# Causal row maxima: the mask added on VectorE instead of by matmuls

## The edit

The four mask matmuls after each causal row tile are left out. In their place VectorE takes the maximum with an instruction that adds a mask from SBUF to the scores, writes the sum back over the scores in PSUM and gives the maximum of the sum as one column. The mask `hidden` (128 x 512, zero but for -1e30 above the diagonal of its last 128 columns) is made once by GpSimd. The instruction takes one chunk of one row tile; the reductions before took both chunks of a tile, and two tiles of equal width, at once. The full layer's reductions stay as they are.

```diff
+                hidden = wq[:, :]
+                hidden_set = sem("hidden_set")
...
-                                                     k64[half, j % 2, 2 * a + i2, 0:w], start=True, stop=not causal(j))
-                                if causal(j):
-                                    for part in range(2):
-                                        for c in range(KC):
-                                            half = slice(64 * c, 64 * c + 64)
-                                            last = pe.matmul(pb[:, 4 + c, at + w - P:at + w], ident64[half, part, :],
-                                                             mask64[half, part, :], start=False, stop=part == 1)
+                                                     k64[half, j % 2, 2 * a + i2, 0:w], start=True, stop=True)
...
-                            elif len(tiles) == 2 and tiles[0][1] == tiles[1][1]:
-                                dve.tensor_reduce(row_cols[:, :, :, 4 * g + tiles[0][1]],
-                                                  pb[:, 4:6, :].rearrange("p c (b n) -> p c b n", b=2),
-                                                  AX_X, ALU.max).then_inc(row_read, 1)
+                            elif causal(j):
+                                if no == 0:
+                                    dve.wait_ge(hidden_set, 1)
+                                for i2, tt, at in tiles:
+                                    w = P * (tt + 1)
+                                    for c in range(KC):
+                                        seen = pb[:, 4 + c, at:at + w]
+                                        last = dve.tensor_tensor_reduce(
+                                            seen, seen, hidden[:, T - w:T], 1.0, LOWEST,
+                                            ALU.add, ALU.max, row_cols[:, c, i2, 4 * g + tt:4 * g + tt + 1])
+                                last.then_inc(row_read, 1)
                             else:
                                 for i2, tt, at in tiles:
-                                    w = P * (tt + 1) if causal(j) else T
-                                    last = dve.tensor_reduce(row_cols[:, :, i2, 4 * g + tt], pb[:, 4:6, at:at + w],
+                                    last = dve.tensor_reduce(row_cols[:, :, i2, 4 * g + tt], pb[:, 4:6, at:at + T],
                                                              AX_X, ALU.max)
                                 last.then_inc(row_read, 1)
...
+                    pool.memset(hidden, 0.0)
+                    pool.drain()
+                    pool.affine_select(out=hidden[:, T - P:T], in_=hidden[:, T - P:T], compare_op=ALU.is_ge,
+                                       fill=MASKED, base=0, pattern=[[-1, P]], channel_multiplier=1)
+                    pool.drain().then_inc(hidden_set, 1)
```

More of the change, by code:

```diff
@@ L35 @@
 MASKED = -1.0e30
+LOWEST = -3.0e38
 WORK = 18432
```

## The computation

```python
scores = jnp.einsum('bhtd,bhsd->bhts', Qf, Kf) * scale
causal = jnp.tril(jnp.ones((Tx, Tx), dtype=bool))
scores = jnp.where(causal[None, None], scores, jnp.finfo(scores.dtype).min)
attn = jax.nn.softmax(scores, axis=-1)
out = jnp.einsum('bhts,bhsd->bhtd', attn, V)
```

## Baseline

| | before |
|---|---|
| time, median of 3 runs | 2186.62 us (2185.08 to 2191.69) |
| profiled execution, its own time / span | 2186.8 us / 2184.9 us |
| whole span: PE / DVE / ACT / POOL busy | 1759.5 / 1244.1 / 835.1 / 763.0 us |
| 900 to 1000 us (causal): PE / DVE / ACT busy, granted clock | 96.04 / 65.73 / 48.86 us, 1.00 |
| 1200 to 1300 us (full): PE / DVE / ACT busy, granted clock | 93.38 / 70.56 / 51.26 us, 1.00 |
| 1900 to 2000 us (causal): PE / DVE / ACT busy, granted clock | 95.50 / 68.18 / 47.47 us, 1.00 |
| mask matmuls (L1109), whole span | 2048 records, 141.1 us busy |

### One profiled run, no edit

How to read it: one execution, slowest core, us unless ns; L and a number is a source line. 1 busy time by engine, 2 the same in 40 slices (tenths; PEclk the granted TensorE clock), 3 DMA queues, 4 the chain that set the end, 5 groups by cost and what they waited for, 6 DMA issues and landing times.

```text
span 2184.9 us, 33991 instructions
## 1 busy us (share of the span) xinstructions
PE 1759.5 (81%) x13352; PEld 879.2 (40%) x13352; DVE 1244.1 (57%) x2038; ACT 835.1 (38%) x842; POOL 763.0 (35%) x792
## 2 busy tenths in 40 slices
PE   2329499832674688999987999999999999999986
PEld 1128255411562344455543333333233355555432
DVE  3344467543233655666675777777666566666630
ACT  2203122132221143444442555555455554444442
POOL 3560454123115244544442312222122144444433
PEclk9959799955797789999997999999899999999985
DMA  9327321001567446656653443344324456666611
GB/s 383 115 84 232 64 29 20 0 20 40 164 178 90 66 70 88 90 81 87 83 80 51 77 67 54 62 67 69 60 50 70 61 83 87 104 95 92 98 42 40
DMA packets 154077, 185.21 MB, mean 85 GB/s; under 512 B 22784, under 2 KB 124608, under 8 KB 151872
## 3 DMA queue, kind: packets, MB, share of 16 engines
q1 hardware_dynamic: 141632, 166.13, 40.4%
q0 software_dynamic: 12288, 16.92, 4.3%
HBM read 67.05 MB, written 38.86 MB: 48 GB/s over the span
## 4 chain that ended last, share of the span: by engine, by line
PE 52%; DVE 6%; POOL 3%; issue 3%; DMA 2%; DVEq 1%; ACT 1%; SPq 1%; POOLq 0%
PE pb L1086 13%; PE pb L1126 12%; PE pb L1103 8%; PE pb L1141 7%; PE pb L1151 5%; PE pb L1145 4%; DVE wdec L1258 4%; PE pb L1109 2%; DMA work<-recips 2%; POOL x_sb L674 2%; DVEq L126 1%; PE pb L1073 1%; ACT work L1234 1%; POOL work L1373 1%; SPq L1391 1%
## 5 line engine op out<-in xcount | busy, mean ns | idle before, releaser
L1258 DVE TENSOR_REDUCE wdec<-pb 128x2 f32<-128x1024 f32 (+2 forms) x640 | 635.4, 1010 | 356.6 <-PE pb L1109 184.6
L1234 ACT ACTIVATE work<-pb 128x2048 f32<-128x2048 f32 x320 | 546.0, 1706 | 461.9 <-PE pb L1086 461.9
L1086 PE MATMUL pb<-arena 17*128 17x512 f32 (+3 forms) x3072 | 355.5, 549 | 9.6 <-ACT work L1234 6.7
L1126 PE MATMUL pb<-work 128*32 128x512 f32 (+3 forms) x3072 | 329.5, 518 | 10.5 <-POOL work L1373 10.2
L1103 PE MATMUL pb<-arena 64*128 64x512 bf16 (+3 forms) x1536 | 254.0, 340 | 96.3 <-DVE wdec L1258 79.9
L1373 POOL TENSOR_SCALAR_AFFINE_SELECT work<-work 128x512 f32<-128x512 f32 x256 | 163.1, 655 | 318.1 <-ACT work L1234 318.0
L1362 POOL TENSOR_TENSOR work<-work 128x512 bf16<-128x512 f32 x96 | 114.6, 1200 | 405.8 <-DVE work L1269 405.8
L1103 PEld LDWEIGHTS pb<-arena 64*128 64x128 bf16 x1536 | 74.7, 94 | 386.0 <-DVE wdec L1258 254.0
L1086 PEld LDWEIGHTS pb<-arena 17*128 17x128 f32 x3072 | 132.3, 192 | 139.2 <-ACT work L1234 64.1
L474 PE MATMUL pb<-ident,work 128*128 128x128 f32 x128 | 33.3, 439 | 135.5 <-ACT work L435 135.3
L1341 POOL TENSOR_TENSOR work<-work 128x512 f32<-128x512 f32 x48 | 62.2, 1295 | 229.2 <-DMA work<-recips 229.2
(11 more groups left out here) (180 smaller groups left out, 2213.3 us busy)
## 6 DMA issues: line engine op xcount, KB each, us to landing
arena<-work SPq DMA_DIRECT2D x576, 128.0 KB, 4.7
work<-recips SPq DMA_DIRECT2D x96, 256.0 KB
work<-sorted_dram SPq DMA_DIRECT2D x64, 260.0 KB, 3.0
result_dram<-work SPq DMA_DIRECT2D x64, 256.0 KB, 2.2
sorted_dram<-work SPq DMA_DIRECT2D x2, 4160.0 KB
arena<-in_ffn_masks SPq DMA_DIRECT2D x8, 1024.0 KB, 29.4
x_sb<-in_x_in SPq DMA_DIRECT2D x8, 512.0 KB, 7.8
out_x<-x_sb SPq DMA_DIRECT2D x8, 512.0 KB, 3.5
```

What stands on the lines that cost most here:

```text
L1086: last = pe.matmul(pb[:, h, at:at + T - q0], k4[rows, i % 2, a, c * P:(c + 1) * P], q4[rows, i % 2, a, q0:T], start=True, stop=True)
L1126: last = pe.matmul(pb[32 * h:32 * h + 32, 6, q0:T], v_aug[:, i % 2, c, a % 2, e, :], probs[:, n % 2, h, at:at + T - q0], start=s == 0, sto ...
L1234: act.activation(probs[:, n % 2, :, 0:w], pb[:, 0:G, 0:w], ACT.Exp, scale=HD ** -0.5).then_inc(exp_done, 1)
L1258: last = dve.tensor_reduce(row_cols[:, :, i2, 4 * g + tt], pb[:, 4:6, at:at + w], AX_X, ALU.max)
```

## On the chip

New time over old: 1.0054, so slower.

The changed kernel takes 2199.02 us (median of 15 runs, 2193.5 to 2207.0), the kernel before in the same sessions 2186.62 us (15 runs): ratio 1.0054, 95% interval 1.0036 to 1.0072. It is slower by about 12 us (8 to 16 by the interval). The profiled execution took 2196.97 us, its span is 2195.1 us.

What follows compares the result with a forecast made beforehand. TensorE was taken to set the pace in the causal layers, tied to VectorE by one pair of row-score banks. Per group, 1.0 us new waiting against 0.7 us removed: +0.3 us times 64, about +19 us, 2205 us, range 2140 to 2290.

Steps and rivals of the forecast that it cites:

- The removed masks: Causal layers, TensorE: 2,048 mask matmuls gone; four delay a steady group's next work by 0.21 us, gain at most 0.7 us per group.
- the 44 us that the chain gave: Mask matmuls' share of the chain of work that ended last in the profile before: 2%, 44 us.
- The 141 us of records: Profile records of the 2,048 mask matmuls, 141 us; they overlap, so the forecast went by the chain instead.
- The added VectorE time: Causal row reductions on VectorE: a group's seven become sixteen instructions, 7.8 us by estimate where the seven cost 6.4.
- the estimates for the entries: Added VectorE time per row entry: +0.14 us for a 512-wide tile, +0.35 and +0.45 us for entries of two tiles.
- The about 2 us for an entry of two tiles: Expected VectorE length of a two-tile entry, bringing TensorE's wait back at three of five entries, 0.3 to 0.6 us longer each.
- New waits: TensorE waiting for VectorE to free the row-score banks: 1.0 us of new waiting per group, for 64 groups.
- The wait of 0.76 us: Wait for VectorE ahead of a row tile, 0.76 us in one place before the change, read as TensorE's.
- The way to the other side: Rival: maximum's write free beyond 0.15 us, waits grow 0.2 us, half a microsecond per group kept, 2155 us; faster given 0.38.

## Review

### Why the prediction was right, and where its terms were off

The forecast was slower by 19 us, 2205 us; measured were 2199.0 against 2186.6 us, slower by 12 us. The direction and the size hold, and that is partly luck. The forecast added 1.0 us of new waiting to every group of heads and took off 0.7 us of removed work. In steady batches 0.63 us and 0.69 us were measured; over 64 groups the same sum would then have given 4 us less than before. The loss came from the ends of the pipeline, which the sum did not treat apart.

**The main cause.** VectorE's reductions of the row tiles became longer, and TensorE may not write the next tile until they are done. Seven reductions of a group became sixteen pairs of instruction and accumulator read, 1.4 us more per group. Two kernels part this from the masks. With the mask matmuls left out and the seven reductions kept, the kernel took 2185.9 us, ratio 0.9985 to the kernel before (interval 0.9947 to 1.0024); so with the masks gone the new reductions cost about 13 us, the whole loss. With the masks kept beside the new reductions it took 2235.9 us, ratio 1.0192 (1.0123 to 1.0261): there they cost 27 to 57 us, and leaving out the masks pays most of that back.

In steady batches at full clock it pays all: a batch takes 51.0 us after and 51.3 us before. Where the pipeline fills and where it drains it does not. In one trace each of seven kernels the start, up to VectorE's first reciprocal for the third batch, took 257 to 263 us with seven reductions there and 269 to 275 us with sixteen instructions; the last but one of the stretches from batch to batch took 46 to 49 us and 54 to 57 us. In the changed kernel the clock has a part in this: that stretch grew from 46.6 to 56.3 us with the granted clock at 0.70 instead of 1.00, TensorE being busy 10.3 us longer with fewer matmuls, and the first two stretches had 0.76 and 0.91 instead of 0.86 and 1.00. Why the clock fell there is open.

Which end counts for more in the time is open. With the old masks and reductions put back in the first two of 16 causal batches alone, and the mask made later, the kernel took 2191.75 us, ratio 0.9998; with them put back in the last batch alone 2189.84 us, ratio 1.0020 (0.9994 to 1.0046); the kernel before beside them took 2189.78 us. By the ratios each brings back more than half of the 12 us, and the runs do not tell the two apart. A part of the start is GpSimd making the mask ahead of the first normalisation (a wait of 9.67 us against 7.17 us).

**The removed masks, put at no more than 0.7 us per group.** Right as a bound. TensorE's busy time fell from 49.3 to 46.5 us per batch of four groups, 0.7 us each. With the new reductions and the masks together the kernel took 2235.9 us (four runs), so beside the new reductions taking the masks away is worth 30 us by the ratios and 37 us by the medians, not far from the 44 us that the chain gave. The 141 us of records would have misled.

**The added VectorE time, 7.8 us for a group's sixteen where the seven cost 6.4.** Right in size: +1.4 us by estimate, 1.34 us measured (busy 1329.8 against 1244.1 us), and the estimates for the entries, 0.14, 0.35 and 0.45 us, stand beside 0.17, 0.33 and 0.41 us. The about 2 us for an entry of two tiles hold a further term, 0.08 us on each instruction for writing out the maximum. It was a guess of mine that no run shows. In its place the runs showed a read of 0.14 us with which the next instruction starts, so that only the last of an entry shows, and entries of two tiles that last 1.62 and 1.64 us.

**New waits, put at 1.0 us per group, in all groups alike.** Too large, and not alike. TensorE's idle time rose from 2.0 to 4.5 us per steady batch, 0.6 us per group, which just cancels the 0.7 us removed. The wait of 0.76 us from which the forecast argued is one of the weight loads; the matmuls had no gap at that place before the change and have one of 0.56 us after it.

**The way to the other side, 2155 us if writing the maximum cost nothing.** Beyond the estimate it cost next to nothing, and the kernel still did not get faster. That rival counted on removed TensorE work coming back as time. Without the masks and with the old reductions, no cost added at all, the kernel took 2185.9 us against 2186.7: nothing came back. At full clock a batch of it took 50.1 us, 1.2 us less; but in most of its batches the granted clock was lower, 0.88 to 0.97, and these took 51 to 57 us. At the one place shown above, an idle stretch of 1.82 us stood ahead of sixteen matmuls that took 1.83 us instead of 1.07, at a granted clock of 0.53. That the clock eats the gain there is read from one trace and was not shown by an experiment: three kernels with matmuls added to fill the waits did not hold the clock.

### What to carry to other kernels

When two engines hand one buffer back and forth, work moved from one to the other must be costed in the steady part and again where the pipeline fills and drains, since what is paid for in one is bare in the other: here a steady batch took 51.0 us instead of 51.3, but the last stretch but one 56.3 us instead of 46.6. Take the busiest engine's work away only after asking what it waits for next: here 2.8 us of matmuls per batch turned into 2.5 us of idle time. A constant that an engine sets up ahead of its first real work delays what waits for that work: here the first normalisation waited 9.67 us instead of 7.17.

### What the runs showed of the hardware that was not expected

- An accumulator read of 0.14 us hides behind the next instruction: in the changed kernel it starts at the same 1896.12 us as the instruction for the tile's second chunk. 143.9 us of such records raised VectorE's busy time, with the change of count and form together, by only 86 us.
- A busy TensorE was no sign of a full clock. In the changed kernel with matmuls of 16 rows added while the pipeline filled, it was busy 40.0 of 40 us (740 to 780 us) and the granted clock stood at 0.59 in the first 20 us and 0.50 in the other 20.
- The mean granted clock of a run did not order the times: 0.876 with the old way in the first two batches and 0.894 for the kernel before beside it, where the ratio of the times is 0.9998.
